# A pre-norm transformer layer with experts: a four-place scratch, weight loads in pieces, a re-timed chain, and products of zeros in fourteen pairs

## The chip, the cores and the metric

The kernel runs on the 8 cores of one Trainium2 chip, each core on its own share of the batch and with no traffic between cores. The metric is device microseconds of the slowest core. "Pair" below means two consecutive slots of the attention (one step of every engine's main loop), and the pairs are numbered from 0.

## The reference

One layer on x of 32 sequences of 256 rows of 128 numbers, 4 sequences to a core:

```python
x = x + attention(layernorm(x))      # 16 heads of 8; relative position terms on keys and on values
x = x + experts(layernorm(x))        # 8 experts of 256, the best two of each row by a gate

# attention, per head:
score = q @ k.T / sqrt(8) + q . rel_emb_k[clip(j - i, -64, 64) + 64]
attn  = softmax(score)
ctx   = attn @ v + sum_j attn[i, j] * rel_emb_v[clip(j - i, -64, 64) + 64]
out   = ctx @ W_out + b_out

# experts, per row: all eight are computed, two weights are not zero
mult  = silu(x @ w0[n]) * (x @ w1[n])
out   = sum_n weight[n] * (mult @ wo[n])
```

## The kernel before

A core's 4 sequences give 8 windows of 128 query rows, and each window 8 slots of two heads: `NS` = 64 slots, 32 pairs. Every engine has its own instruction list, written out in program order; engines meet only through semaphores.

In a pair, for slots s and s+1, TensorE (PE) runs `scores_and_logits` (L547: the scores of s and s+1, and the relative logits of the slots s+6 and s+7, eight products that lie beside each other in the array), then `transposes(s-2)` and `transposes(s-1)` (L578: the probabilities of the pair before, into the bank PT), and in some pairs `value_products` (L593) or `context` (L612). VectorE (DVE) runs `head_logits(s)` (L975: score plus bias, with the row minimum), copies logits out (`take_logits`, L967), runs `head_logits(s+1)`, and ends some pairs with `own_rows` (L989), which reads what `value_products` wrote. ScalarE (ACT) copies logits (`take_logits`, L816), runs `exps(s)` (L824), copies the transposed probabilities of the pair before out of PT (`take_pT(s-2)`, L832), then `exps(s+1)` and `take_pT(s-1)`. `transposes(s-1)` waits until `take_pT(s-2)` has emptied PT (L581).

The relative logits must be shifted by a row's number. They go out to a DRAM scratch `lscr` and come back with another pitch: SyncE (SP) issues `store_logits(q)` (L299) and, one pair later, `load_bias(q)` (L308), three pairs ahead of `head_logits` that adds it. The scratch has two places for each half of a sequence, so `store_logits(q)` waits until `load_bias(q-2)` has landed (L304). A border of the scratch, which holds zeros, is written once per place (L295, L326). SP's list is in order: a store that waits holds back all that stands behind it.

The tables `PRE` and `POST` (L46) say at which half slot each step of a "chain" runs: normalising and projecting the next sequence (PRE), and for a finished sequence the context, the output projection, the second norm and the gate (POST). Each engine's function `chain(hs)` looks them up, four times in a pair. Most chain steps go through one bank, LX, one after another.

From slot 28 (`FFN_SLOT`, pair 14) on, every slot also holds half an expert: `hidden` (L632, six products) on PE, `tanh` on ACT, `silu` and `gated` on DVE, and `output` (L654). The pairs 0 to 13 hold no expert. After the last slot the rest of the experts runs alone. The expert weights `w0` and `w1` are loaded with one DMA each (L336), split into two parts by GpSimd (POOL, `split`, L400), and `wo` comes with one DMA (L339).

`keep_busy` (L669) runs products of zeros whose result nobody reads; the kernel before has 9 at the very start and 10 behind the first projection (`BUSY`, L57, L675, L680).

## Time and profile before

| what | value |
|---|---|
| median of 3 runs | 290.47 us (289.38 to 291.13) |
| the profiled execution | 292.25 us |
| its span, slowest core (core 1) | 290.4 us |
| spans of the 8 cores | 282.1 to 290.4 us |
| mean granted TensorE clock of the cores | 0.853 (core 1) to 0.891 |
| busy share of core 1 | PE 80%, DVE 61%, ACT 49%, POOL 15% |

The span of core 1 falls into five stretches, cut where `head_logits` of a pair begins on DVE: the start (0 to 25.89 us), pairs 0 to 13 without experts (to 123.99 us), pairs 14 and 15 (to 139.54 us), pairs 16 to 30 with experts (to 236.85 us), and from pair 31 on the end, nearly all experts. A granted clock of 1.00 is 2.4 GHz and 0.50 is 1.2 GHz; a mean between them is a stretch that held some of each. PE's busy time is the union of its instructions, whose ends are modelled, so a PE that is busy all the time need not be at its peak.

### The profile page before, as it was taken

The numbers are of one execution on the slowest core, as the hardware profiler recorded it, in microseconds if no ns is written. First come the engines' busy times: TensorE is split into PE (matmuls) and PEld (weight loads), VectorE is DVE, ScalarE is ACT, GpSimd is POOL, SyncE is SP. The second block draws the span as 40 slices with busy tenths as digits, with TensorE's granted clock in tenths as the row PEclk, the third lists the DMA queues.
The fourth block names the chain that finished last, engine by engine and source line by source line (L and its number), as shares of the span: only waits on it lengthen the run. The fifth ranks groups of instructions, "written<-read, shape, count | busy, mean of one in ns | idle before, by whom it ended". The sixth has DMA issues, their size and how long they took to land.

```text
span 290.4 us, 6767 instructions; the slowest of 8 cores (282.1 to 290.4 us)
## 1 busy us (share of the span) xinstructions
PE 232.0 (80%) x2513; PEld 199.3 (69%) x2513; DVE 177.8 (61%) x599; ACT 141.4 (49%) x299; POOL 43.3 (15%) x63
## 2 busy tenths in 40 slices
PE   4751585687676778888799889888988998997995
PEld 1331363577465556778789879687987887897994
DVE  2552442424535565465786889667778955758985
ACT  1233465444645765254666775575675564122220
POOL 6050378630011102000111020000002000002000
PEclk9595555557977955597999999999999999999999
DMA  6637967673367333343334334543655000000000
GB/s 158 213 121 182 226 209 201 211 204 110 111 158 204 112 111 109 108 111 111 109 93 128 110 110 111 131 131 108 160 147 165 0 20 3 2 0 3 20 0 18
DMA packets 42016, 32.97 MB, mean 113 GB/s; under 512 B 1792, under 2 KB 41088, under 8 KB 41856
## 3 DMA queue, kind: packets, MB, share of 16 engines
q1 hardware_dynamic: 41552, 32.01, 39.6%
q10 hardware_dynamic: 432, 0.53, 0.9%
q8 instruction: 20, 0.33, 0.5%
q14 instruction: 12, 0.10, 0.1%
HBM read 18.38 MB, written 14.17 MB: 112 GB/s over the span
## 4 chain that ended last, share of the span: by engine, by line
PE 61%; DVE 15%; issue 9%; DMA 6%; ACT 5%; SPq 1%; POOL 1%; DVEq 0%; ACTq 0%; POOLq 0%
PE gx_b L606 10%; PE pt_b L589 9%; PE gx_b L664 6%; PE gx_b L623 6%; DVE sneg L984 4%; PE h_b L649 4%; DMA bias<-lscr 3%; ACT pT L843 3%; PE sa_b L538 3%; PE h_b L651 3%; PE h_b L650 3%; PE gx_b L626 3%; PE rb_b L664 2%; DMA mown<-ek_win 2%; ACT prob L829 2%
## 5 line engine op out<-in xcount | busy, mean ns | idle before, releaser
L829 ACT ACTIVATE prob<-sneg,nmax 128x256 f32<-128x256 f32 x128 | 57.9, 502 | 21.5 <-DVE nmax L984 21.4
L589 PE MATMUL pt_b<-small_sb,prob 128*128 128x128 f32 x256 | 47.0, 315 | 14.1 <-ACT pT L843 13.9
L984 DVE CUSTOM_DVE_ANT_0 sneg<-sa_b,bias 128x256 f32<-128x256 f32 x64 | 24.5, 420 | 42.1 <-PE sa_b L538 31.7
L589 PEld LDWEIGHTS pt_b<-small_sb,prob 128*128 128x128 f32 x256 | 34.5, 163 | 19.8 <-ACT prob L829 12.6
L843 ACT ACTIVATE pT<-pt_b 128x512 f32<-128x512 f32 x64 | 37.8, 591 | 20.8 <-PE pt_b L589 20.4
L995 DVE TENSOR_TENSOR mown<-gx_b,own 128x1024 f32<-128x1024 f32 x16 | 19.6, 1224 | 29.9 <-PE gx_b L606 29.9
L606 PE MATMUL gx_b<-pT,evt 128*64 128x128 f32 x384 | 32.0, 331 | 3.9 <-ACT pT L843 2.3
L649 PE MATMUL h_b<-xw_hi,w_hi 128*128 128x256 f32 x104 | 34.0, 327 | 0.1
L606 PEld LDWEIGHTS gx_b<-pT,evt 128*64 128x64 f32 x384 | 27.6, 170 | 7.7 <-issue 6.8
L651 PE MATMUL h_b<-xw_hi,w_lo 128*128 128x256 f32 x104 | 29.3, 282 | 0.0
L650 PE MATMUL h_b<-xw_lo,w_hi 128*128 128x256 f32 x104 | 29.2, 281 | 0.0
L664 PE MATMUL gx_b<-wo_sb,ffn 128*128 128x128 f32 x200 | 27.5, 282 | 0.5 <-DVE mown L995 0.4
L538 PE MATMUL sa_b<-qk 32*128 32x256 f32 x64 | 18.6, 372 | 11.1 <-DVE nmax L984 6.9
L664 PEld LDWEIGHTS gx_b<-wo_sb,ffn 128*128 128x128 f32 x200 | 25.2, 197 | 0.9 <-DVE mown L995 0.9
L984 DVE CUSTOM_DVE_ANT_0 sneg<-sb_b,bias 128x256 f32<-128x256 f32 x64 | 24.3, 417 | 0.0
L538 PEld LDWEIGHTS sa_b<-qk 32*128 32x128 f32 x64 | 11.3, 218 | 18.3 <-issue 11.2
L649 PEld LDWEIGHTS h_b<-xw_hi,w_hi 128*128 128x128 f32 x104 | 19.8, 190 | 3.1 <-DVE ffn L1065 0.4
L623 PE MATMUL gx_b<-pT,val 128*32 128x128 f32 x512 | 21.4, 288 | 0.4 <-DVE resid L1083 0.4
L850 ACT ACTIVATE ffn<-h_b 128x512 f32<-128x512 f32 x26 | 15.4, 591 | 10.2 <-PE h_b L651 10.2
L1083 DVE SCALAR_TENSOR_TENSOR resid<-gx_b,wf,resid 128x128 f32<-128x128 f32 x50 | 15.1, 343 | 8.0 <-PE gx_b L664 8.0
L650 PEld LDWEIGHTS h_b<-xw_lo,w_hi 128*128 128x128 f32 x104 | 19.9, 191 | 0.0
L651 PEld LDWEIGHTS h_b<-xw_hi,w_lo 128*128 128x128 f32 x104 | 19.6, 189 | 0.0
(154 smaller groups left out, 467.0 us busy)
## 6 DMA issues: line engine op xcount, KB each, us to landing
lscr<-lrow SPq DMA_DIRECT2D x32, 384.0 KB, 3.3
bias<-lscr SPq DMA_DIRECT2D x32, 384.0 KB, 4.6
lscr<-pT SPq DMA_DIRECT2D x4, 256.0 KB, 5.2
pT<-vscr SPq DMA_DIRECT2D x1, 1024.0 KB, 6.2
ffn<-w SPq DMA_DIRECT2D x1, 1024.0 KB, 10.8
wo_sb<-w SPq DMA_DIRECT2D x1, 1024.0 KB, 8.8
resid<-x SPq DMA_DIRECT2D x4, 128.0 KB, 3.6
out<-resid SPq DMA_DIRECT2D x4, 128.0 KB, 2.8
```

Source lines behind the costliest of these rows:

```text
L538: return mm(SCORE[s % 2][:, S * i:S * i + S], qk[rows, b % 2, g, 0, P * c:P * c + P], qk[rows, b % 2, g, 1, :], start=True, stop=True)
L589: last = tr(PT[:, S * kc + P * i:S * kc + P * i + P], prob[:, s % 4, i, P * kc:P * kc + P], ident)
L606: last = mm(GX[64 * par:64 * par + 64, P * a:P * a + P], evt[:, c, at, :], pT[:, w % 2, kc, :, 8 * t:8 * t + 8], start=(k == 0), stop=(k = ...
L623: mm(GX[32 * m:32 * m + 32, P * g:P * g + P], val[:, b % 2, kc, 4 * g + m, :], pT[:, w % 2, kc, 4 * g + m, :], start=(kc == 0), stop=False)
L649: mm(o_m, w01_hi[:, i, e, cols], xw_hi[:, b % 2, :], start=True, stop=False)
L650: mm(o_m, w01_hi[:, i, e, cols], xw_lo[:, b % 2, :], start=False, stop=False)
L651: last = mm(o_m, w01_lo[:, i, e, cols], xw_hi[:, b % 2, :], start=False, stop=True)
L664: last = mm(OUTB[k][:, D * c:D * c + D], act_of[j % RING][:, S * m + P * c:S * m + P * c + P], wo_sb[:, e, m, :], start=(m == 0), stop=(m ...
L829: f(prob[:, s % 4, i, :], sneg[:, s % 2, i, :], ACT.Exp, bias=nmax[:, s % 2, i:i + 1], scale=-1.0).then_inc(s_exp, 1)
L843: f(pT[:, w % 2, :, h0:h0 + 5:4, :], PT[:, :].rearrange("p (c h q) -> p c h q", c=NC, h=2), ACT.Copy).then_inc(s_pt, 1)
L984: V.tensor_tensor_reduce(out=sneg[:, s % 2, i, :], in0=SCORE[s % 2][:, S * i:S * i + S], in1=bias[:, q % 4, 2 * (s % 2) + i, col:col + S], ...
L995: V.tensor_tensor(mown[:, 4 * half:4 * half + 4, :, :].rearrange("p a h (e q) -> p (a h) e q", e=2), GX[:, :].rearrange("p (k q) -> p k q" ...
```

## The change

- The scratch `lscr` has four places for each half; `store_logits(q)` waits for the load of four stores back, from the ninth store on.
- The borders of eight places are written instead of four, one DMA each: four ahead of the loop, the other four in the first four pairs.
- `w0`, `w1` and `wo` come in four DMAs each of 256 KB, one per pair from pair 0, 4 and 9 on; POOL splits one piece per pair.
- `PRE` and `POST` have other numbers: ROWS_T, PROJECT and HI_LO come later by a slot to a slot and a half, NORM earlier by half a slot, VALUES earlier by seven slots; OUT_PROJ to WEIGHTS come later by half a slot to a slot.
- ACT runs `take_pT` ahead of `exps` in both halves of a pair.
- DVE runs `own_rows` behind the first `head_logits` of the next pair, no longer at the end of its own.
- PE runs eight products of zeros (128x512, bf16, into the bank H0) in each of the pairs 0 to 13: four at the pair's start, two ahead of each `transposes`. The zeros have an SBUF tile of their own.

```diff
-PRE = {"SUMS": (-16, 0), "NORM": (-14, 1), "ROWS_T": (-13, 0), "PROJECT": (-12, 0), "HI_LO": (-12, 1),
-       "STACK0": (-8, 0), "STACK1": (-8, 0), "STACK2": (-6, 0), "STACK3": (-4, 0), "VALUES": (-2, 0)}
-POST = {"CX0": (14, 0), "CX1": (22, 0), "CN_T": (23, 0), "OUT_PROJ": (24, 0), "NORM2": (25, 0), "XS": (25, 1),
-        "GATE": (26, 0), "GATE_SUM": (27, 0), "WEIGHTS": (27, 1)}
+PRE = {"SUMS": (-16, 0), "NORM": (-14, 0), "ROWS_T": (-12, 0), "PROJECT": (-11, 0), "HI_LO": (-10, 0),
+       "STACK0": (-8, 0), "STACK1": (-8, 0), "STACK2": (-6, 0), "STACK3": (-4, 0), "VALUES": (-9, 0)}
+POST = {"CX0": (14, 0), "CX1": (22, 0), "CN_T": (23, 0), "OUT_PROJ": (24, 1), "NORM2": (25, 1), "XS": (26, 1),
+        "GATE": (27, 0), "GATE_SUM": (28, 0), "WEIGHTS": (28, 1)}
...
-W_SLOT = (1, 4)
-SPLIT_SLOT = (5, 10)
-WO_SLOT = 16
+
+W_SLOT = (0, 8)
+SPLIT_SLOT = (4, 12)
+WO_SLOT = 18
...
+FILL = {s_: (4,2,2) for s_ in range(0, FFN_SLOT, 2)}
...
-        zeros = zeros_f.bitcast(BF16)[:, 0:512]
+        zeros_sb = sb("zeros_sb", [P, 512], BF16)
+        zeros = zeros_sb[:, :]
...
-        lscr = nc.dram_tensor("lscr", [NC, 2, P, 4, PITCH], F32, kind="Internal").ap()
+        lscr = nc.dram_tensor("lscr", [NC, 4, P, 4, PITCH], F32, kind="Internal").ap()
...
-                if q >= 2:
-                    sp.wait_ge(s_br[(q - 2) % 4], 16 * ((q - 2) // 4 + 1))
+                if q >= 8:
+                    sp.wait_ge(s_br[q % 4], 16 * (q // 4 - 1))
...
-            for i in range(2):
-                sp.dma_start(lscr[1, i, :, :, 0:P], zv).then_inc(s_lm[1], 16)
-
...
+                if slot in (0, 2, 4, 6):
+                    margin(1, slot // 2)
+                for i in range(2):
+                    k = (slot - W_SLOT[i]) // 2
+                    if slot % 2 == 0 and 0 <= k < 4:
+                        sp.dma_start(raw_w[i][:, 512 * k:512 * k + 512].rearrange("p (n h) -> p n h", n=2),
+                                     (w0, w1)[i].rearrange("n e h -> e n h")[:, 2 * k:2 * k + 2, :]
+                                     ).then_inc(s_raw[4 * i + k], 16)
...
             for slot in range(0, SLOTS, 2):
+                fill = FILL.get(slot, (0, 0, 0))
+                keep_busy(fill[0], H0)
                 scores_and_logits(slot)
...
                 chain(2 * slot)
+                keep_busy(fill[1], H0)
                 if 2 <= slot < NS + 2:
                     transposes(slot - 2)
...
                 chain(2 * slot + 2)
+                keep_busy(fill[2], H0)
                 if 2 <= slot < NS + 2:
                     transposes(slot - 1)
...
-                if slot < NS:
-                    exps(slot)
...
                 chain(2 * slot)
                 if 2 <= slot < NS + 2:
                     take_pT(slot - 2)
+                if slot < NS:
+                    exps(slot)
...
                 if slot < NS:
                     head_logits(slot)
+                for half in EV.get(slot - 1, []):
+                    own_rows(*half)
...
-                for half in EV.get(slot + 1, []):
-                    own_rows(*half)
```

The order on PE in pair 3 (slots 6 and 7), before: `sb_b` and `h_b<-ek,qk` are the last two of the eight products of `scores_and_logits`, `pt_b` the transposes, and the last row opens pair 4.

```order
L538 MATMUL sb_b<-qk 128x256
L531 MATMUL h_b<-ek,qk 128x192
L589 MATMUL pt_b<-small_sb,prob 128x128 [waits s_pt,s_exp]
L589 MATMUL pt_b<-small_sb,prob 128x128 x3
L589 MATMUL pt_b<-small_sb,prob 128x128 [waits s_pt,s_exp]
L589 MATMUL pt_b<-small_sb,prob 128x128 x3
L538 MATMUL sa_b<-qk 128x256 [waits s_stk3,s_la,s_ld,s_ttr]
```

And the same place of the changed kernel, where `h_b<-zeros_sb` is a product of zeros and `lx_b<-wqkv_sb,xnT` the projection of the values.

```order
L555 MATMUL sb_b<-qk 128x256
L548 MATMUL h_b<-ek,qk 128x192
L688 MATMUL h_b<-zeros_sb 128x512 x2
L606 MATMUL pt_b<-small_sb,prob 128x128 [waits s_pt,s_exp]
L606 MATMUL pt_b<-small_sb,prob 128x128 x3
L539 MATMUL lx_b<-wqkv_sb,xnT 128x128 [waits s_qk32]
L539 MATMUL lx_b<-wqkv_sb,xnT 128x128
L688 MATMUL h_b<-zeros_sb 128x512 x2
L606 MATMUL pt_b<-small_sb,prob 128x128 [waits s_pt,s_exp]
L606 MATMUL pt_b<-small_sb,prob 128x128 x3
L688 MATMUL h_b<-zeros_sb 128x512 x4
```

Two products of zeros now stand ahead of each group of transposes and four ahead of the next pair's scores; the values of sequence 1 have come forward from pair 7.

The order on ACT in pair 4 (slots 8 and 9), before: `lrow` is the copy of logits, `qk` that of a projected stack, `prob` the exps, `pT` the copy of transposed probabilities.

```order
L821 ACTIVATE lrow<-h1_b 128x384
L814 ACTIVATE qk<-lx_b 128x512
L829 ACTIVATE prob<-sneg,nmax 128x256 x2
L843 ACTIVATE pT<-pt_b 128x2x2x128
L829 ACTIVATE prob<-sneg,nmax 128x256 x2
L843 ACTIVATE pT<-pt_b 128x2x2x128
```

And in the changed kernel.

```order
L843 ACTIVATE lrow<-h1_b 128x384
L836 ACTIVATE qk<-lx_b 128x512
L867 ACTIVATE pT<-pt_b 128x2x2x128
L851 ACTIVATE prob<-sneg,nmax 128x256 x2
L867 ACTIVATE pT<-pt_b 128x2x2x128
L851 ACTIVATE prob<-sneg,nmax 128x256 x2
```

The copy, which frees the bank PT for the next transposes, no longer stands behind two exps, and the exps now stand behind the copy. This holds for all 32 pairs, also those with experts.

The order on SP around pair 0, before: `lscr<-lrow` is a store of logits, `bias<-lscr` a load, `lscr<-pT` the border of zeros, `ffn<-w` the load of `w0`; `s_br` is the landing of a load.

```order
L306 DMA lscr<-lrow 512x1x192 [waits s_br0,s_la,s_ld]
L324 DMA resid<-x 128x2x128
L326 DMA lscr<-pT 512x1x128 x2
L306 DMA lscr<-lrow 512x1x192 [waits s_br1,s_la,s_ld]
L317 DMA bias<-lscr 128x4x192 [waits s_lw0]
L336 DMA ffn<-w 128x8x256
L306 DMA lscr<-lrow 512x1x192 [waits s_br2,s_la,s_ld]
```

And in the changed kernel.

```order
L316 DMA lscr<-lrow 512x1x192 [waits s_la,s_ld]
L334 DMA resid<-x 128x2x128
L316 DMA lscr<-lrow 512x1x192 [waits s_la,s_ld]
L327 DMA bias<-lscr 128x4x192 [waits s_lm0_1,s_lw2]
L302 DMA lscr<-pT 512x1x128
L346 DMA ffn<-w 128x2x256
L316 DMA lscr<-lrow 512x1x192 [waits s_la,s_ld]
```

The stores no longer wait for a load (`s_br` is gone here), and the borders and the weights stand one piece per pair behind the load.

## Rows read from the trace of the kernel before

**Rows 1.** The page: span of the slowest core and of all.

```profile
span 290.4 us, 6767 instructions; the slowest of 8 cores (282.1 to 290.4 us)
```

**Rows 2.** The page's 40 slices of 7.26 us: PE's busy share, granted clock.

```profile
PE   4751585687676778888799889888988998997995
...
PEclk9595555557977955597999999999999999999999
```

**Rows 3.** Windows of core 1: stretch, length, busy us (instructions), clock, DMA.

```profile
core 1: us, PE busy (x) PEld busy (x) DVE busy (x) ACT busy (x) POOL busy (x), PEclk, DMA share, GB/s
...
25.89:123.99 98.10, 69.75 (x627) 55.46 (x627) 45.80 (x181) 51.31 (x111) 25.95 (x29) 0.64 0.58 161
30.63:37.10 6.47, 3.49 (x19) 2.67 (x19) 2.95 (x14) 3.44 (x8) 3.28 (x4) 0.50 0.96 210
73.72:79.01 5.29, 2.76 (x24) 2.00 (x24) 2.82 (x13) 3.26 (x8) 0.00 (x0) 1.00 0.51 144
94.25:100.15 5.90, 4.56 (x114) 3.70 (x112) 2.71 (x12) 3.70 (x8) 1.28 (x1) 1.00 0.47 134
...
123.99:139.54 15.55, 12.88 (x170) 11.52 (x169) 8.60 (x29) 7.84 (x17) 0.00 (x0) 0.89 0.37 104
139.54:236.85 97.31, 89.18 (x1168) 80.53 (x1167) 76.97 (x266) 61.56 (x134) 6.26 (x10) 1.00 0.42 114
...
236.85:290.40 53.55, 47.32 (x488) 45.18 (x488) 37.37 (x100) 14.93 (x29) 1.65 (x3) 1.00 0.02 6
```

**Rows 4.** Windows of all cores, 190 to 290 us: core 6, lowest clock.

```profile
190.00:290.00 100.00, 86.41 (x1004) 80.45 (x1004) 68.57 (x207) 38.70 (x81) 3.32 (x6) 0.97 0.16 45
```

**Rows 5.** Timeline of PE: four products of zeros early in a burst, four late.

```profile
11.66 1.91 PE L671 MATMUL pt_b<-pT 128*128 128x512 bf16 x4
...
14.22 1.04 PE L671 MATMUL pt_b<-pT 128*128 128x512 bf16 x4
```

**Rows 6.** Waits, 25.9 to 124 us: who, for whom; us, times, longest.

```profile
DVE mown L995 <- PE gx_b L606: 21.8, 6, 5.3
...
PE pt_b L589 <- ACT pT L843: 13.9, 11, 3.9
...
PE sa_b L538 <- DVE nmax L984: 6.9, 1, 6.9
...
DVE sneg L984 <- issue: 5.4, 1, 5.4
```

**Rows 7.** Timeline of pair 10: start, us; in brackets idle before, releaser.

```profile
94.77 0.91 ACT L829 ACTIVATE prob<-sneg,nmax 128x256 f32<-128x256 f32 x2 [0.66 <-DVE nmax L984]
95.58 0.57 ACT L843 ACTIVATE pT<-pt_b 128x512 f32<-128x512 f32 x1
...
94.39 0.60 PE L589 MATMUL pt_b<-small_sb,prob 128*128 128x128 f32 x4
96.30 0.63 PE L589 MATMUL pt_b<-small_sb,prob 128*128 128x128 f32 x4 [1.31 <-ACT pT L843]
```

**Rows 8.** Waits of SP's queue, whole span.

```profile
SPq L304 <- DMA bias<-lscr: 63.7, 15, 5.6
...
SPq L297 <- DMA vscr<-small: 4.0, 1, 4.0
```

**Rows 9.** DMA issues: KB each, median us from issue to landing.

```profile
lscr<-lrow SPq DMA_DIRECT2D x32, 384.0 KB, 3.3
bias<-lscr SPq DMA_DIRECT2D x32, 384.0 KB, 4.6
```

**Rows 10.** Timeline, DVE in pair 0: the sums of sequence 1.

```profile
29.95 0.49 DVE L930 BATCH_NORM_STATS2 stat<-resid 128x6 f32<-128x128 f32 x2 [2.12 <-DMA resid<-x]
```

**Rows 11.** Timeline of pair 24, with an expert: exps, tanh, silu.

```profile
193.57 0.91 ACT L829 ACTIVATE prob<-sneg,nmax 128x256 f32<-128x256 f32 x2
...
194.94 0.59 ACT L850 ACTIVATE ffn<-h_b 128x512 f32<-128x512 f32 x1
...
195.87 0.67 DVE L1065 SCALAR_TENSOR_TENSOR ffn<-ffn,h_b 128x512 f32<-128x512 f32 x1
```

More of the change, by code:

```diff
@@ L242, in layer_program @@
         s_ld, s_la = sem("s_ld"), sem("s_la")
-        s_lw = [sem(f"s_lw{i}") for i in range(2)]
+        s_lw = [sem(f"s_lw{i}") for i in range(4)]
         s_br = [sem(f"s_br{i}") for i in range(4)]
@@ L292, in _, with margin @@
             zv = zeros_f.rearrange("p (h m) -> p h m", h=4)
-            sp.wait_ge(s_zero, 1)
-            for i in range(2):
-                sp.dma_start(lscr[0, i, :, :, WIN:PITCH], zv).then_inc(s_lm[0], 16)
+            sp.wait_ge(s_zero, 2)
+            def margin(c, k):
+                cols = (slice(WIN, PITCH), slice(0, P))[c]
+                sp.dma_start(lscr[c, k, :, :, cols], zv).then_inc(s_lm[c][k // 2], 16)
+            for k in range(4):
+                margin(0, k)
             sp.wait_ge(s_vscr, 48)
@@ L324, in _ @@
             sp.dma_start(resid[:, 1, :, :], x_v[1]).then_inc(s_x[1], 16)
-            for i in range(2):
-                sp.dma_start(lscr[1, i, :, :, 0:P], zv).then_inc(s_lm[1], 16)
             for slot in range(SLOTS):
@@ L350, in _ @@
         def _(gp_):
+            gp_.memset(zeros, 0.0).then_inc(s_zero, 1)
             gp_.memset(zeros_f, 0.0).then_inc(s_zero, 1)
@@ L439, in _ @@
                 for i in range(2):
-                    if SPLIT_SLOT[i] <= slot < SPLIT_SLOT[i] + 4:
-                        split(i, slot - SPLIT_SLOT[i])
+                    k = (slot - SPLIT_SLOT[i]) // 2
+                    if slot % 2 == 0 and 0 <= k < 4:
+                        split(i, k)
         @block.tensor
@@ L667, in output, with keep_busy @@
                 taken.append((s_add, 2 * j + 2))
-            def keep_busy(times):
+            def keep_busy(times, o=PT):
                 for _ in range(times):
-                    mm(PT[:, :], zeros[:, 0:P], zeros[:, :], start=True, stop=True)
+                    mm(o[:, :], zeros[:, 0:P], zeros[:, :], start=True, stop=True)
             pe.wait_ge(s_zero, 1)
@@ L840, in take_pT @@
                     act.wait_ge(s_far_ps, 2)
-                    act.wait_ge(s_lm[1], 32)
+                    for c in range(NC):
+                        for i in range(2):
+                            act.wait_ge(s_lm[c][i], 32)
                 h0 = heads_of(n)[0]
@@ L911, in _ @@
                 chain(2 * slot + 1)
-                if slot < NS:
-                    exps(slot + 1)
                 chain(2 * slot + 2)
@@ L916, in _ @@
                     take_pT(slot - 1)
+                if slot < NS:
+                    exps(slot + 1)
                 chain(2 * slot + 3)
```

41 lines of the change are left out of this document (21 added, 20 removed).

## The prediction

> **What bounds the kernel now.** I read the 40 slices first, then the stretches, then the waits of the longest stretch, then one of its pairs. The 290.4 us of core 1 [rows 1] hold a granted clock that lies at half or between the levels in most slices up to the 19th, and at 9 (full) in the rest [rows 2]. The windows cut this by stage [rows 3]: pairs 0 to 13 take 98.10 us, 7.0 us a pair, at a mean clock of 0.64, with PE busy 69.75 us, DVE 45.80 and ACT 51.31. Pairs 16 to 30 take 97.31 us with the experts' work on top, at a clock of 1.00 and PE busy 89.18 us, which is 0.92 of the time. So the pairs without experts are no cheaper than those with: they run slowly because PE has too little to do, falls to 1.2 GHz, and then needs long for the little. Two pairs of that stage that were at 2.4 GHz throughout show it: 5.29 us with PE busy 2.76, and 5.90 us with PE busy 4.56 [rows 3], 5.6 us on average against 7.0.
>
> What the stage waits for at full clock shows in pair 10 [rows 7]. The second group of transposes starts 1.31 us late. The first group ended at 94.99, but ACT was in two exps (94.77 to 95.68), so the copy that frees the bank ran from 95.58 on only. Over the stage this wait is 13.9 us in 11 times [rows 6]. DVE's 21.8 us in front of `own_rows` are idle time of an engine that is not the bound, except where the next `head_logits` stands behind it.
>
> **The change part by part.**
> *Products of zeros.* Four late in an early burst take 1.04 us, four early 1.91 us [rows 5]. Taking the last one's own tail off (the difference of three starts to the next) I estimate 0.216 us each at 2.4 GHz and 0.427 at 1.2. Eight in a pair are 1.73 us, in 14 pairs 24.2 us of PE; at 1.2 GHz they would be 47.8. The same rows show that a burst of zeros takes the clock up: 1.91 became 1.04 within it, so zeros count as work. PE's work in the stage, as busy time by mean clock, is 69.75 x 0.64 = 44.6 us at 2.4 GHz. Nearest bounds are 14 x 2.76 = 39 and 14 x 4.56 = 64; I take 46, near the first, as the busy and slow pairs are the same ones. With zeros that is 70 us.
>
> How much of the stage is then PE? With experts it is 0.92 [rows 3]; without, 0.77 and 0.52 in the two pairs at full clock. I take 0.87, near the first: in pair 10 nearly all of PE's idle 1.34 us was the wait for the copy, and the swap on ACT and the two products ahead of the transposes fill most of that. 70 / 0.87 = 80.5 us. The first pairs still begin at 1.2 GHz, because PE idles while the first bias comes in (it waits 6.9 us [rows 6], which no zeros fill, as those of pair 0 run before that wait). One pair's zeros (1.7 us more) and one pair's work (3.49 us busy at 0.50, half of it lost, 1.7) cost 3.5 us there [rows 3]. So 84 us in place of 98: **-14 us**.
>
> On the clock, a rule speaks against a denser PE. From 190 to 290 us the lowest mean clock of the eight cores is 0.97, with PE busy 86 of 100 us [rows 4]. The Trainium skill, "TensorE: Matmul & The Clock Gate", Part 1, says that a die is held at 13/16 of the clock once three of its cores run dense products of data that is not constant, and that all-zero operands don't trip this. Were it to act on the last 150 us, PE's 89.18 + 47.32 us of work there would be an estimated 31 us longer by that page's figure; the trace shows no sign of it.
>
> *Pairs 14 and 15.* They take 15.55 us, part of it at half clock (mean 0.89), PE busy 12.88 us [rows 3]. If they are entered at full clock, 12.88 x 0.89 / 0.92 = 12.5 us: **-3 us**.
>
> *Four places.* SP stands 63.7 us in 15 waits for a load to land before a store [rows 8], and a store and a load are 3.3 and 4.6 us from issue to landing [rows 9]. A store is then tied to the load issued a pair before, so a pair can't be shorter than 4.6 us plus two issues, about 5.8. Without it the logits have two pairs for 7.9 us, 4 us a pair. That lifts a floor which lies at the very pair length forecast (84 / 14 = 6.0), so I count no gain of its own; it is a condition of the 84. It also lets the load of sequence 1 go out before the first bias has landed: DVE stood 2.12 us for it [rows 10], at most 2 us more to gain, kept for the range.
> *Weights in pieces, more borders.* SP issues nine more loads and four more borders, some 0.6 us each, behind the load of a pair and ahead of the next store; SP's idle time hides them. They answer the worst delay in the stage, 5.4 us in which DVE waited for a bias behind a whole weight [rows 6]: 0 to 5.4 us, inside the 84. The two borders that come earlier at the start lie in SP's 4.0 us wait [rows 8]. The wait of the first piece of `wo` for POOL's last split holds SP behind that pair's load, and the next store is due a pair later: nothing. If that cover fails, one pair is late by some 4 us.
> *Copy ahead of exps, with experts.* Here PE puts `hidden` between the scores and the first transposes. The copy waits for those, so the exps, formerly in that gap (193.57), follow it and push the tanh from 194.94 by up to 0.9 us. But silu started at 195.87, 0.34 us after the tanh had ended, because DVE was busy [rows 11]. So up to 0.6 us of silu a pair, and DVE has 20 us of idle time in the 97.31 [rows 3]. Bounds for 15 pairs: -2 to +8 us; I take 0.
> *`own_rows` later, chain moved.* Each is the same instructions in another place. The 1.23 us no longer hold up the first `head_logits`, but the logits' copy and the second; the chain's steps have more room. Bounds -3 to +2 us, taken as 0. The end (53.55 us) has the same work; the last sequence's xs comes a pair later, with an `output` and a `hidden` between it and its reader.
>
> Sum: -14 - 3 = -17 us on the execution of 292.25 us (290.4 us of span and 1.85 around it). The median, 290.47, lies 1.8 us below that execution; the same -17 from it gives **273.5 us**.
>
> **The rivals.**
> *The zeros stand on the path.* PE is in order, so zeros also delay work that was ready. If all 1.73 us of a pair add to the 5.6 us of a full-clock pair, the stage is 14 x 7.33 = 102.6 us: +4.5, less 3 for pairs 14 and 15, 292 us. For it: four of the eight stand ahead of the scores, which start each pair's chain over DVE and ACT. Against: DVE and ACT have 45.80 and 51.31 us of work in a stage of 84, so they can run late. Half of it gives 280 us.
> *The clock does not hold.* The slower side. If a pair still has a gap that drops the clock, the zeros cost double. With 70 us of work, 0.87 busy, the stage is 70 / (0.87 x clock): it equals today's 98.1 us at a mean clock of 0.82, and at today's 0.64 it is 126 us, 316 us in all. For it: in the stage the clock rose and fell several times [rows 2]. Against: the burst of zeros [rows 5] and the pairs with experts, which at 0.92 never fell.
> *The exps come too late with experts.* 0.91 us in each of 17 pairs, all on the path: 15.5 us, 289 us. A third of it: 279.
> *More is gained than the sum says.* With 0.92 busy, 1 us at the start and all 2 us of the early load: 70 / 0.92 + 1 - 2 = 75 us, -23; with 3 from the chain, -26 - 3: 261 to 264 us.
> *DMA becomes the bound.* The stage moves 161 GB/s at a share of 0.58; in 84 us it would be 188 at 0.68, while one pair had 210 at 0.96 [rows 3]. If transfers then hold the stage at 0.96, it lasts 98.1 x 0.58 / 0.96 = 59 us: not a bound, but latencies grow; 2 or 3 us.
> *A denser chip has its clock lowered* in the last 150 us, by the lowest stretch seen [rows 4] 3%, 4 us: 278.
>
> **How the numbers follow.** Forecast 0.52 (own range 268 to 280); more gained 0.20; zeros on the path, half or all, 0.11; exps late 0.06; clock not held 0.05; DMA or a lowered clock 0.06. Range 262 to 286: it holds the first two, most of the halves of the third and fourth, and leaves out some 0.15. A difference under 0.5% (1.45 us) can't be told from none. Slower holds the clock rival and a part of the zeros' worst case, 0.06; the same 0.04; faster 0.90.
>
> **What would show it.** Right: a granted clock of 1.00 from about pair 2 on, the stage 80 to 88 us, PE busy 0.85 or more of it, the wait of the second transposes nearly gone, SP no longer waiting for loads in front of stores. Wrong: halves in the clock beyond pair 3, DVE and ACT waiting for scores while PE runs zeros, silu waiting for tanh in the pairs with experts by more than 0.5 us a pair.

## The result

The changed kernel takes 278.55 us (median of 4 runs, 276.92 to 279.06) against 290.54 us for the kernel before beside it (289.38 to 291.13). The ratio is 0.958, with a 95% interval of 0.954 to 0.962: 12.0 us faster. The forecast was 273.5 us, a gain of 17 us, with a range of 262 to 286. The direction and the range held; the size fell short, and, as the experiments show, so did the reason that was given for most of it.

In some executions, whatever the kernel, the cores of one die show a lower clock and the time is some per cent longer: the ratios and intervals in this document leave these out, the medians of the experiments hold them.

The profiled execution took 276.92 us, the lowest of its four; that of before took 292.25 us, 1.7 us above its median. So between the two traces 15.3 us are gone, where the medians differ by 12.0. First the page of the changed kernel: its span, the two lines of slices of 6.9 us (compare [rows 2]), and its costliest new group.

```profile
span 275.1 us, 7006 instructions; the slowest of 8 cores (271.3 to 275.1 us)
...
PE   4673898999897879979987988799889898998995
...
PEclk9599599999999997999999999999999999999998
...
L688 PE MATMUL h_b<-zeros_sb 128*128 128x512 bf16 x112 | 32.3, 394 | 0.0
```

The granted clock, which in before lay at 5 or 7 in 14 of the first 19 slices, now does so in five of them. By this picture the zeros did their work. The windows of core 7, the slowest, say what that was worth: start of pair 0 to start of pair 14 with all 14 pairs without experts, then pairs 14 and 15, 16 to 30, and the end (columns as in [rows 3]).

```profile
core 7: us, PE busy (x) PEld busy (x) DVE busy (x) ACT busy (x) POOL busy (x), PEclk, DMA share, GB/s
26.30:106.76 80.46, 71.06 (x728) 48.91 (x729) 45.40 (x173) 50.52 (x109) 26.29 (x29) 0.94 0.71 200
...
106.76:118.23 11.47, 10.62 (x169) 9.47 (x167) 10.66 (x36) 7.85 (x18) 0.00 (x0) 1.00 0.42 112
118.23:220.94 102.71, 90.40 (x1168) 80.75 (x1168) 77.97 (x268) 61.50 (x135) 6.22 (x10) 1.00 0.39 111
220.94:275.10 54.16, 47.51 (x488) 45.24 (x488) 37.45 (x100) 14.79 (x29) 1.66 (x3) 0.99 0.02 6
```

Against [rows 3]: pairs 0 to 13 from 98.10 to 80.46 us (-17.6), pairs 14 and 15 from 15.55 to 11.47 (-4.1), pairs 16 to 30 from 97.31 to 102.71 (**+5.4**), the end from 53.55 to 54.16 (+0.6), the start +0.4. Together -15.3. So the stage that the forecast put at 84 us is shorter than forecast, and a stage that it took as unchanged has lost 5.4 us at an unchanged clock of 1.00. This loss has its own rows. Waits of pairs 16 to 30, who for whom, us in all, times, longest:

```profile
PEld gx_b L681 <- DVE mown L1019: 5.4, 8, 0.9
...
PE gx_b L681 <- DVE mown L1019: 3.5, 7, 0.7
...
PEld gx_b L640 <- DVE resid L1107: 2.7, 2, 1.9
...
PE gx_b L640 <- DVE resid L1107: 2.2, 2, 1.6
...
DVE ffn L1089 <- ACT ffn L874: 1.8, 5, 0.4
```

The first two were 0.3 us of PEld in before: `output` (L681) writes the bank GX and waits until `own_rows` (`mown`, L1019) has read it. The next two are context products (L640) that wait for the experts' rows to be added (`resid`, L1107), 0.4 us of PE in before. The last is silu waiting for tanh, the place where the exps moved behind the copy were thought to hurt: 1.8 us over 15 pairs. The timeline of pair 30 (start, us; in brackets the idle time before and its releaser) shows both waits in one place:

```profile
213.50 1.22 DVE L1019 TENSOR_TENSOR mown<-gx_b,own 128x1024 f32<-128x1024 f32 x1
...
214.77 1.16 PE L681 MATMUL gx_b<-wo_sb,ffn 128*128 128x128 f32 x8 [0.65 <-DVE mown L1019]
...
215.32 0.17 DVE L1071 TENSOR_SCALAR gs<-ge 128x2 f32<-128x2 f32 x1
...
216.90 0.17 DVE L1085 TENSOR_TENSOR wf<-wa,wb 128x16 f32<-128x16 f32 x1
216.99 0.60 DVE L1107 SCALAR_TENSOR_TENSOR resid<-gx_b,wf,resid 128x128 f32<-128x128 f32 x2
...
217.64 0.65 PE L640 MATMUL gx_b<-pT,val 128*32 128x128 f32 x16 [0.56 <-DVE resid L1107]
```

DVE starts `own_rows` at 213.50, after the first `head_logits`; `output` can't begin before it ends at 214.72. Then DVE computes the gate's weights (215.32 to 217.07) ahead of adding the expert's rows (L1107), and the context products wait for that.

In pairs 0 to 13 the waits that the forecast named are gone or small: of [rows 6], DVE's 21.8 us for `mown` have no row any more, and PE's 13.9 us for the copy `pT` are 2.1. Not all of the latter is the order's: the zeros ahead of the transposes fill a part of it, as experiments 2 and 12 show (6.3 us with the zeros in the old order, 6.6 with the new order and no zeros).

```profile
PE sa_b L555 <- DVE nmax L1008: 5.5, 1, 5.5
DVE sneg L1008 <- DMA bias<-lscr: 5.4, 1, 5.4
...
PE pt_b L606 <- ACT pT L867: 2.1, 6, 0.3
```

Pair 0's first bias is left (5.4 and 5.5 are one wait, seen from two engines). And DVE's wait for the scores has become the longest of the stage, 26.1 us in place of 17.6. First before, then after:

```profile
DVE sneg L984 <- PE sa_b L538: 17.6, 6, 5.1
...
DVE sneg L1008 <- PE sa_b L555: 26.1, 11, 4.0
```

On SP's queue no wait for a load stands ahead of a store (63.7 us in [rows 8]); stores now wait for the logits themselves:

```profile
SPq L314 <- ACT lrow L843: 82.5, 23, 5.6
...
SPq L316 <- DVE lrow L996: 33.4, 30, 3.3
```

### The profile page after: what moved, and what is told of

The parts are those of the page before. It is cut to its first block, busy times and chain, and to the rows that moved or that the text cites. A ratio compares the mean times of both kernels' runs of the same rounds, so it can differ in the third digit from the quotient of the medians.

```text
span 275.1 us, 7006 instructions; the slowest of 8 cores (271.3 to 275.1 us)
## 1 busy us (share of the span) xinstructions
PE 235.2 (85%) x2625; PEld 192.0 (70%) x2625; DVE 180.1 (65%) x599; ACT 140.4 (51%) x299; POOL 44.0 (16%) x64
## 4 chain that ended last, share of the span: by engine, by line
PE 71%; DVE 11%; ACT 6%; issue 5%; DMA 5%; DVEq 0%; SPq 0%; ACTq 0%
PE gx_b L623 9%; PE pt_b L606 9%; PE h_b L688 8%; PE gx_b L681 6%; PE gx_b L640 6%; PE h_b L666 4%; PE sa_b L555 4%; ACT pT L867 4%; DVE mown L1019 3%; PE h_b L668 3%; PE h_b L667 3%; PE gx_b L643 3%; PE rb_b L681 2%; DMA mown<-ek_win 2%; DMA bias<-lscr 2%
## 5 line engine op out<-in xcount | busy, mean ns | idle before, releaser
L606 PE MATMUL pt_b<-small_sb,prob 128*128 128x128 f32 x256 | 39.8, 279 | 2.1 <-ACT pT L867 2.1
L606 PEld LDWEIGHTS pt_b<-small_sb,prob 128*128 128x128 f32 x256 | 30.5, 144 | 10.2 <-issue 6.5
L688 PE MATMUL h_b<-zeros_sb 128*128 128x512 bf16 x112 | 32.3, 394 | 0.0
L623 PE MATMUL gx_b<-pT,evt 128*64 128x128 f32 x384 | 26.1, 287 | 6.1 <-ACT pT L867 4.7
L681 PE MATMUL gx_b<-wo_sb,ffn 128*128 128x128 f32 x200 | 27.4, 280 | 4.0 <-DVE mown L1019 4.0
L623 PEld LDWEIGHTS gx_b<-pT,evt 128*64 128x64 f32 x384 | 22.4, 143 | 9.2 <-issue 7.8
L681 PEld LDWEIGHTS gx_b<-wo_sb,ffn 128*128 128x128 f32 x200 | 24.3, 191 | 6.1 <-DVE mown L1019 6.0
L555 PE MATMUL sa_b<-qk 32*128 32x256 f32 x64 | 16.2, 332 | 8.7 <-DVE nmax L1008 5.5
L555 PEld LDWEIGHTS sa_b<-qk 32*128 32x128 f32 x64 | 9.6, 188 | 18.2 <-issue 12.1
L640 PE MATMUL gx_b<-pT,val 128*32 128x128 f32 x512 | 20.0, 274 | 2.2 <-DVE resid L1107 2.2
L874 ACT ACTIVATE ffn<-h_b 128x512 f32<-128x512 f32 x26 | 15.3, 587 | 12.5 <-PE h_b L668 12.5
L1019 DVE TENSOR_TENSOR mown<-gx_b,own 128x1024 f32<-128x1024 f32 x16 | 19.5, 1220 | 2.0 <-PE gx_b L623 2.0
```

Of the source, the lines that this page charges most:

```text
L555: return mm(SCORE[s % 2][:, S * i:S * i + S], qk[rows, b % 2, g, 0, P * c:P * c + P], qk[rows, b % 2, g, 1, :], start=True, stop=True)
L606: last = tr(PT[:, S * kc + P * i:S * kc + P * i + P], prob[:, s % 4, i, P * kc:P * kc + P], ident)
L623: last = mm(GX[64 * par:64 * par + 64, P * a:P * a + P], evt[:, c, at, :], pT[:, w % 2, kc, :, 8 * t:8 * t + 8], start=(k == 0), stop=(k = ...
L640: mm(GX[32 * m:32 * m + 32, P * g:P * g + P], val[:, b % 2, kc, 4 * g + m, :], pT[:, w % 2, kc, 4 * g + m, :], start=(kc == 0), stop=False)
L681: last = mm(OUTB[k][:, D * c:D * c + D], act_of[j % RING][:, S * m + P * c:S * m + P * c + P], wo_sb[:, e, m, :], start=(m == 0), stop=(m ...
L688: mm(o[:, :], zeros[:, 0:P], zeros[:, :], start=True, stop=True)
```

## The experiments

Theory at the start: the gain is the clock's, bought by the zeros; the order of instructions on ACT, DVE and in the chain gives little. Rival: the zeros cost PE what the clock returns, and the gain is the order's. Times are medians, with the ratio to the kernel before, run beside them, and its 95% interval; the kernel before took 290.61 us beside experiments 1 to 4, 290.99 beside 5 to 8, 291.16 beside 9 to 11 and 290.32 beside 12. The ratio of the changed kernel is 0.958 [0.954, 0.962]. The intervals of experiments 5, 7 and 8 hold this ratio and those of 3 and 4 touch its interval, so there a difference of 2 or 3 us to the changed kernel is not shown by the medians alone; it is read from the length of the stages on the eight cores.

**1. The changed kernel without the zeros.**

```
-FILL = {s_: (4,2,2) for s_ in range(0, FFN_SLOT, 2)}
+FILL = {}
```

> The changed kernel without its products of zeros; all other edits stay. Theory (the clock): the gain of the pairs without experts is the zeros'. Without them the granted clock in pairs 0 to 13 falls back to 0.6 to 0.75 and the stage lasts 92 to 99 us (changed kernel 80.5, before 98.1), the whole kernel 288 to 296 us. Rival (the order): the scratch, the copy ahead of the exps and the chain gave the gain, and the zeros cost time on the path: the stage lasts 75 to 82 us, the kernel 272 to 280 us.

278.69 us, 0.963 [0.956, 0.970]: the same as with the zeros (278.55). The clock fell as the theory said, and the time did not follow. Windows of its slowest core, pairs 0 to 13:

```profile
26.78:106.04 79.26, 61.01 (x628) 49.31 (x629) 45.48 (x173) 50.14 (x109) 26.17 (x29) 0.75 0.75 204
```

0.75 instead of 0.94, PE busy 61.01 us instead of 71.06, and the stage is 79.26 us instead of 80.46. As the reason of the whole gain the clock has fallen; the rival's range holds.

**2. The kernel before with the zeros alone** (same places and counts as in the change).

```
             for slot in range(0, SLOTS, 2):
+                fill = FILL.get(slot, (0, 0, 0))
+                keep_busy(fill[0], H0)
                 scores_and_logits(slot)
...
                 chain(2 * slot)
+                keep_busy(fill[1], H0)
...
                 chain(2 * slot + 2)
+                keep_busy(fill[2], H0)
```

> The kernel before with the products of zeros alone (and their own tile), in the same three places of the pairs 0 to 13. Theory (the clock): the clock in the stage rises to 0.85 to 0.95 and the stage takes 82 to 90 us, and since the pairs with experts keep their old order (97 us), the kernel takes 275 to 282 us, much like the changed kernel. Rival (the other edits are needed): the store that waits for a load holds a pair at about 5.8 us or more, PE still idles, the clock falls again, and the kernel takes 284 to 292 us.

289.78 us, 0.998 [0.994, 1.002]: no change. Windows of its slowest core, pairs 0 to 13:

```profile
26.77:124.21 97.44, 76.57 (x718) 51.17 (x730) 46.01 (x182) 51.55 (x111) 25.96 (x29) 0.86 0.59 161
```

A clock of 0.86 for one of 0.64, and 97.44 us for 98.10. This is not yet a clock without effect, as the zeros add work to PE while they raise it. On the four cores whose clock stood at 1.00 all through pairs 4 to 7, these took 26.3 to 26.4 us; on the other four, at 0.78 to 0.94, 28.4 to 31.1; in before they take 28.7 on the mean, at 0.67. DVE's wait for the bank that `own_rows` reads is still among the longest of that stretch, and PE's wait for the copy is down from 13.9 to 6.3 us:

```profile
DVE mown L1004 <- PE gx_b L610: 14.8, 5, 4.2
...
PE pt_b L593 <- ACT pT L852: 6.3, 8, 3.2
```

**3 and 4. Undo one order edit each**: `own_rows` back to the end of a pair's code on DVE (own_back), and the steps of POST at their old numbers (post_back).

```
                 if slot < NS:
                     head_logits(slot)
-                for half in EV.get(slot - 1, []):
-                    own_rows(*half)
...
                 chain(2 * slot + 3)
+                for half in EV.get(slot + 1, []):
+                    own_rows(*half)
```

> The changed kernel with own_rows back at the end of its own pair. Theory: with experts, output(j) in the bank GX waits for own_rows, which now stands behind a head_logits; undone, PE's wait of 3.5 us in pairs 16 to 30 goes and these pairs take 98 to 100 us (changed kernel 102.7), the kernel 2 to 4 us less (274 to 277). Rival (the exps behind the copy make the pairs with experts slow): no more than 1 us of difference.

276.44 us, 0.949 [0.944, 0.955]: 2.1 below the changed kernel. On seven of its cores pairs 16 to 30 take 98.9 to 99.0 us at clock 1.00, against 102.7 in after; the wait of `output` for `mown` has no row there any more. Pairs 0 to 13 are 2.2 us longer on the mean of the cores. There DVE's wait in front of `own_rows` is back, on all eight cores (9.0 to 11.7 us in the stage); on the slowest, from 26 to 106 us:

```profile
DVE mown L1019 <- PE gx_b L623: 7.9, 4, 2.8
```

> The changed kernel with the numbers of POST as before (OUT_PROJ to WEIGHTS half a slot to a slot earlier). Theory: the gate's weights leave the pairs with a context (pairs 22 and 30, 9.2 and 8.1 us), where add_expert and then the context waited behind them, and PE's 1.5 us wait for xs in pair 13, after which the clock fell, goes: 2 to 4 us less (274.5 to 276.5). Rival: the steps of the earlier numbers wait for each other as before in pairs 12, 20 and 28, and the kernel takes the same or up to 3 us more.

281.43 us, 0.967 [0.962, 0.973]: 2.9 above the changed kernel, so the expectation of a gain fell. Pairs 16 to 30 take 101.5 us at clock 1.00, 1.2 less than in after, but pairs 0 to 13 take 81.5 on the mean of the cores, 2.3 more.

**5 and 6. Undo one of the transfers' edits each**: two places of scratch (with the store's old wait for a load), and the weights whole, in their old slots.

```
-                if q >= 8:
-                    sp.wait_ge(s_br[q % 4], 16 * (q // 4 - 1))
+                if q >= 2:
+                    sp.wait_ge(s_br[(q - 2) % 4], 16 * ((q - 2) // 4 + 1))
```

> The changed kernel with two scratch places for each half, as before: a store waits again for the load of two stores back, and four borders are written; all else stays, the zeros too. Theory (after the two runs without and with the zeros alone): the stage without experts was held by the chain of transfers and waits, and the four places carry most of the gain there: the stage takes 86 to 94 us (changed kernel 80.5), the kernel 284 to 290 us, SP waits for loads again by 40 us or more. Rival (the order on the engines carries it): the stage takes 79 to 83 us and the kernel 277 to 280 us.

281.30 us, 0.973 [0.954, 0.991]: 2.8 us above after, between the two expectations. Pairs 0 to 13 take 81.5 us on the mean of the cores, 2.3 more than in after, and pairs 0 to 3 hold all of it. SP's wait for loads is back:

```profile
SPq L314 <- DMA bias<-lscr: 70.8, 20, 5.8
```

```
-W_SLOT = (0, 8)
-SPLIT_SLOT = (4, 12)
-WO_SLOT = 18
+W_SLOT = (1, 4)
+SPLIT_SLOT = (5, 10)
+WO_SLOT = 16
```

> The changed kernel with w0, w1 and wo in one DMA each, at the slots of before, and the splits on POOL as before. Theory: a whole weight stands ahead of the stores and loads of one pair; in pairs 0 to 7 that costs 3 to 6 us (the changed kernel takes 40 to 41 us there), the kernel takes 281 to 285 us. Rival: with four places a load is never late by more than the pairs it has in hand, no difference over 1 us.

286.37 us, 0.994 [0.987, 1.000]: 7.8 us above after, more than expected. Windows of its slowest core, pairs 0 to 7:

```profile
26.45:74.43 47.98, 38.16 (x357) 25.11 (x358) 24.28 (x88) 27.58 (x59) 21.41 (x22) 0.89 0.77 206
```

And the same pairs of the changed kernel:

```profile
26.30:67.09 40.79, 36.69 (x357) 24.48 (x358) 24.28 (x88) 27.35 (x59) 18.03 (x18) 0.92 0.83 237
```

The same work of DVE and ACT, 7.2 us longer. The trace shows where: the biases issued at 32.62 and 46.51 us, each behind a whole weight that was still under way, took 9.9 and 9.8 us to land, and `head_logits` of pairs 3 and 5 began 0.12 us after them. In the same pairs of the changed kernel a bias takes 4.2 to 7.3 us.

**7. The exps ahead of the copy again**, in all pairs.

```
+                if slot < NS:
+                    exps(slot)
                 if slot == CONST_SLOT:
...
                     take_pT(slot - 2)
-                if slot < NS:
-                    exps(slot)
```

> The changed kernel with the exps ahead of the copy in both halves of every pair, as before. Theory: without experts PE's wait for the copy comes back (2.1 us in the changed kernel, 13.9 before), and the stage takes 2 to 6 us more than 80.5; with experts the order makes no difference over 1 us (102.7 us). Kernel 280 to 285 us. Rival (the exps come too late with experts): pairs 16 to 30 take 99 us or less, and the kernel 275 to 279 us.

280.18 us, 0.970 [0.952, 0.988]. Pairs 0 to 13 take 82.9 us on the mean of the cores instead of 79.2; pairs 16 to 30 101.85 instead of 102.71, the end 53.7 instead of 54.2. The window of pairs 16 to 30, slowest core:

```profile
121.53:223.38 101.85, 90.15 (x1167) 80.68 (x1167) 77.43 (x267) 62.16 (x134) 6.26 (x10) 1.00 0.40 112
```

So, with the zeros in place, the copy ahead of the exps is worth 3.7 us where there are no experts and costs 0.9 + 0.5 where there are.

**8. Half the zeros**, (2,1,1) a pair in place of (4,2,2).

> The changed kernel with half the zeros: two ahead of the scores and one ahead of each group of transposes, four in a pair. Theory (zeros stand on the path at full clock as much as they earn): where the clock stays at 1.00 the pairs 8 to 11, 24.8 us on every core of the changed kernel, take 21 to 22.5 us, since 4 x 4 x 0.216 = 3.5 us of PE go; the clock holds in some pairs and falls in others, 0.80 to 0.92 in the stage, and the kernel takes 274 to 279 us. Rival (the zeros lie in idle time): pairs 8 to 11 stay within 0.7 us of 24.8, and with a lower clock the kernel takes 279 us or more.

275.17 us, 0.953 [0.938, 0.967], 3.4 us below after. Of the numbers of zeros tried four a pair has the shortest stage: pairs 0 to 13 take 74.9 us on the mean of the cores, 79.2 with eight and 77.0 with none. Pairs 8 to 11 hold the price of a zero, as the changed kernel runs them at a clock of 1.00 with eight and with four. Their windows on the slowest core, first the kernel before:

```profile
79.00:104.64 25.64, 18.17 (x224) 14.81 (x226) 12.40 (x48) 14.87 (x33) 2.96 (x4) 0.83 0.56 152
```

The kernel before with the zeros alone:

```profile
82.89:108.67 25.78, 20.88 (x252) 14.39 (x257) 12.59 (x49) 14.95 (x32) 2.95 (x4) 1.00 0.56 157
```

The changed kernel:

```profile
67.09:92.01 24.92, 21.92 (x260) 14.99 (x261) 12.82 (x50) 14.87 (x33) 6.60 (x8) 1.00 0.66 186
```

The changed kernel with half its zeros:

```profile
68.65:90.91 22.26, 18.56 (x244) 13.34 (x245) 12.82 (x49) 14.76 (x33) 6.60 (x8) 1.00 0.75 194
```

And without zeros:

```profile
67.30:89.99 22.69, 17.05 (x225) 13.81 (x226) 12.82 (x49) 14.07 (x32) 6.60 (x8) 0.87 0.75 202
```

From the changed kernel to the one with half its zeros 16 products are gone, 16 x 0.216 = 3.5 us of PE by the forecast's estimate, and 2.7 us of time: of these second four zeros in a pair three quarters of the length lie on the path (on every core the four pairs take 24.8 to 24.9 us with eight and 22.0 to 22.3 with four). The first four cost nothing on balance: 22.69 us without, at a clock of 0.87, and 22.26 with them, at 1.00. In the old order the four pairs go from 25.64 us at 0.83 to 25.78 at 1.00 with eight zeros a pair: what the clock gives back, the zeros take.

**9 and 12. The two halves of the change by themselves, both without zeros.** First the transfers alone (four places, weights in pieces, early load; order as before), then the order alone (two places, whole weights).

> The kernel before with the transfers' part of the change alone: four scratch places, their borders, and the weights in four DMAs each with the splits to match. No zeros, old tables, old order on ACT and DVE. Theory (transfers carried the gain): the pairs 0 to 7 take 42 to 45 us on the slowest core (before 53, changed kernel 41), the pairs 16 to 30 keep 97.3 us, and the kernel takes 276 to 282 us: the whole gain of the change or nearly. Rival (the parts need each other): PE's wait for the copy behind the exps and the low clock hold the stage at 90 us or more, and the kernel takes 284 to 290 us.

289.08 us, 0.987 [0.980, 0.994], as the rival had it. The gain lies in pairs 0 to 3; the rest of the stage runs as in before. The window of pairs 0 to 13, slowest core:

```profile
26.76:121.05 94.29, 69.65 (x627) 54.42 (x628) 45.88 (x181) 51.13 (x111) 26.18 (x29) 0.65 0.69 173
```

Its waits in that stretch, the same two as in [rows 6]:

```profile
DVE mown L1019 <- PE gx_b L623: 21.1, 6, 5.0
...
PE pt_b L606 <- ACT pT L867: 10.3, 12, 1.8
```

> The order's part of the change alone: the tables, the copy ahead of the exps, own_rows later; two scratch places, whole weights at the old slots, no zeros. Measured so far: transfers alone 289.1, zeros alone 289.8, transfers and order 278.7 without zeros. Theory (transfers and order need each other): the pairs 0 to 7 stay held by the weights and the scratch, 50 us or more on the slowest core, the pairs with experts cost 5 us more, and the kernel takes 286 to 294 us: no gain. Rival (the order alone carries it): the stage takes 82 to 86 us and the kernel 279 to 284 us.

280.23 us, 0.966 [0.960, 0.972]. The expectation that order and transfers need each other fell: the order alone gives 10.1 of the 12 us. (It also issues two of the borders in the first two pairs, as the changed kernel does.) Windows of its slowest core, pairs 0 to 13 and 16 to 30:

```profile
27.09:108.01 80.92, 59.48 (x628) 47.87 (x629) 45.37 (x174) 50.05 (x109) 26.02 (x29) 0.76 0.67 188
120.06:224.28 104.22, 91.91 (x1167) 82.25 (x1167) 78.07 (x267) 61.42 (x135) 6.22 (x10) 0.98 0.38 107
```

Its wait for the copy in pairs 0 to 13; DVE's wait for the bank that `own_rows` reads has no row:

```profile
PE pt_b L599 <- ACT pT L859: 6.6, 8, 1.4
```

A single core of a single execution wanders by a few us in this stage, so the comparison is best made with the mean of the eight cores of each profiled execution. Cut at the first `head_logits` of a pair on DVE, length in us and, in brackets, granted clock:

| | pairs 0-3 | 4-7 | 8-11 | 12-13 | 0-13 | 14-15 | 16-30 | end |
|---|---|---|---|---|---|---|---|---|
| before | 23.2 | 28.7 | 25.4 | 17.7 | 94.9 (0.68) | 14.0 | 97.3 | 53.8 |
| zeros alone | 23.4 | 27.8 | 25.8 | 16.1 | 93.2 (0.91) | 12.6 | 97.3 | 54.2 |
| transfers alone | 18.7 | 28.1 | 26.6 | 18.1 | 91.5 (0.68) | 13.9 | 97.3 | 53.6 |
| order alone | 21.5 | 22.7 | 21.9 | 14.0 | 80.1 (0.78) | 11.6 | 103.3 | 54.2 |
| order + transfers | 18.4 | 22.5 | 22.6 | 13.5 | 77.0 (0.79) | 11.5 | 103.6 | 54.2 |
| after (all) | 17.7 | 22.8 | 24.9 | 13.8 | 79.2 (0.96) | 11.5 | 103.5 | 54.2 |
| after, half zeros | 18.4 | 20.8 | 22.2 | 13.5 | 74.9 (0.91) | 11.5 | 103.3 | 54.2 |

Read by differences: the order gives -14.8 us in pairs 0 to 13, -2.4 in 14 and 15, and takes 6.0 back with experts. The transfers give another 3.1 to 3.4, all in pairs 0 to 3. The eight zeros add 2.2 us to the mean of pairs 0 to 13. That the median doesn't show this 2.2 is in good part the slowest core's doing: without zeros the cores spread from 73.5 to 79.3 us in this stage, with them from 77.9 to 80.5.

What the clock itself is worth shows where the cores of one execution, with the same instructions, stood at different clocks: the lengths go with it. In us, clock in brackets:

| | cores at a lower clock | cores at 1.00 |
|---|---|---|
| before, pairs 14-15 | 15.2 to 15.6 (0.89) | 12.6 to 12.7 |
| order alone, pairs 12-13 | 16.4 and 17.3 (0.54, 0.51); 13.3 (0.87) | 11.7 |
| half zeros, pairs 4-7 | 22.1 to 22.3 (0.85) | 19.5 to 21.0 |

So the low clock has a price of its own (32 products of pair 13 shown below take 3.52 us at 0.53, and 1.97 at full clock), though not the 14.8 us: in pairs 4 to 7 the order takes 6.0 us off with the clock at 0.71, after 0.67.

**10 and 11. The pieces put together.** First each order where it pays: half the zeros, and from pair 14 on `own_rows` and the exps in their old places.

```
-FILL = {s_: (4,2,2) for s_ in range(0, FFN_SLOT, 2)}
+FILL = {s_: (2,1,1) for s_ in range(0, FFN_SLOT, 2)}
...
+                if FFN_SLOT <= slot < NS:
+                    exps(slot)
                 chain(2 * slot)
...
-                for half in EV.get(slot - 1, []):
+                for half in EV.get(slot - 1, []) if slot - 2 < FFN_SLOT else []:
                     own_rows(*half)
...
+                for half in EV.get(slot + 1, []) if slot >= FFN_SLOT else []:
+                    own_rows(*half)
```

> The changed kernel with four zeros a pair (2, 1, 1), own_rows at the end of its own pair and the exps ahead of the copy from pair 14 on. If the terms measured one by one add up (half the zeros -3.4, own_rows back with experts -3.8, the exps first with experts -0.9 and -0.5 at the end), it takes 269 to 272 us. Rival: without own_rows behind it the exps' order costs nothing or gains nothing, 271 to 273 us.

269.76 us, 0.928 [0.922, 0.934], as expected. Pairs 16 to 30 take 98.3 us on the mean; 102.7 less 3.8 and 0.9 from experiments 3 and 7 would be 98.0.

The second adds to this the chain's steps at numbers of their own.

```
-..."XS": (26, 1),
-        "GATE": (27, 0), "GATE_SUM": (28, 0), "WEIGHTS": (28, 1)}
+..."XS": (26, 0),
+        "GATE": (27, 0), "GATE_SUM": (29, 0), "WEIGHTS": (29, 1)}
```

This was aimed at two rows of after. One is the wait of the context products for `resid` shown above; the other a gap in pair 13 (timeline of PE in after):

```profile
99.37 0.38 PE L770 MATMUL lx_b<-small_sb,cn 128*128 128x128 f32 x2
101.28 0.61 PE L777 MATMUL lx_b<-small_sb,xs 128*128 128x8 f32 x4 [1.53 <-ACT xs L908]
...
102.71 3.52 PE L623 MATMUL gx_b<-pT,evt 128*64 128x128 f32 x32
```

A window around it:

```profile
98.14:106.76 8.62, 7.09 (x64) 5.83 (x63) 4.09 (x19) 4.44 (x10) 0.72 (x1) 0.80 0.33 94
```

ACT's copy of `xs` stood behind two exps, PE idled 1.53 us, and the 32 products behind it took 3.52 us, at a mean clock of 0.53 (0.80 is that of the whole window; in a later pair of before the same 32 take 1.97 us at full clock). All eight cores have the idle time, but the clock fell on three of them: there pairs 12 and 13 take 14.8 us, on the others 13.1 to 13.2.

> The same with XS half a slot earlier and the gate's sum and weights a slot later (29 in place of 28), behind the add_expert of their pair. Theory: PE's wait for xs in pair 13 goes, and in pairs 22 and 30 add_expert and the context no longer stand behind 1.7 us of weights: 1.5 to 3 us less than the version without it, 267 to 270 us. Rival: the pair is bound by PE, no difference over 1 us.

265.85 us, 0.910 [0.905, 0.915], the best of all, 3.9 below experiment 10 where 1.5 to 3 were expected: 25.3 us below the kernel before and 12.7 below after's median. Windows of its slowest core, pairs 0 to 13 and 16 to 30:

```profile
26.83:104.31 77.48, 63.10 (x678) 45.22 (x679) 45.23 (x173) 50.14 (x109) 26.29 (x29) 0.89 0.77 206
115.78:210.58 94.80, 88.43 (x1168) 80.64 (x1167) 77.25 (x266) 60.79 (x134) 6.26 (x10) 1.00 0.45 120
```

In pairs 16 to 30 the context products' wait for `resid` is down to one row, and `output`'s wait for `mown` has none:

```profile
PEld gx_b L640 <- DVE resid L1111: 0.2, 1, 0.2
```

Pairs 16 to 30 are now 2.5 us shorter than in before, and pairs 12 and 13 take 11.8 us at a clock of 1.00 on all cores.

## Why the prediction came out as it did

**What bounds the kernel: wrong as the one reason.** The prediction read [rows 2, 3] as "they run slowly because PE has too little to do, falls to 1.2 GHz, and then needs long for the little". The rows are right, the "because" was not shown by them. Zeros alone lift the clock from 0.68 to 0.91 and take no more than 1.7 us off pairs 0 to 13, which fits that they cost nearly what the clock gives back; the order alone takes 14.8 us off at a clock of 0.78, 6.0 of them in pairs 4 to 7 at 0.71. There the low clock was in the main a sign that PE stood waiting for DVE and ACT, and they for it. In pairs 12 to 15 it was a cause as well, as the cores at different clocks show.

**Zeros, -14 us: the step that failed.** Its result is close (84 us forecast for pairs 0 to 13, 80.46 measured), but by luck: the zeros did not bring it. Taken out of the changed kernel, all eight give 2.2 us back on the mean of the cores, and half of them 4.3; added to the kernel before, they gain 1.7 (one execution each). PE's work was sized well: without the zeros it is 61.01 x 0.75 = 45.8 us for the 46 taken. But in this step "70 / 0.87 = 80.5 us" divided PE's work by a busy share, as if PE's work set the time. Half of it happened as written: the clock rose to 0.94 and PE's share to 71.06 / 80.46 = 0.88. But without zeros the same length comes at a share of 61.01 / 79.26 = 0.77, so the share was filled up, not the limit. The Trainium skill, "Perfetto Trace Analysis", section "Identifying the Most-Contended Engine", holds the busy time of products for a bad measure of how close TensorE is to its peak, and the busy share of the weight loads for a good one. These two runs fit that: PEld's share is 48.91 / 80.46 = 0.61 with and 49.31 / 79.26 = 0.62 without zeros, alike as the times are. The price of the zeros was known to the forecast: the rival "The zeros stand on the path" came true in part. The second four of a pair cost 4.3 us over pairs 0 to 13 (74.9 to 79.2), a third of their 12.1 us by the estimate of 0.216 each, and three quarters in pairs 8 to 11; the first four paid for themselves. The gain that hid this came from edits that had been put at nothing. The rival had a chance of 0.11.

**The signs named in advance could not tell the two apart.** Of those for "right", PE's share, the length of the stage, the wait of the second transposes and SP's queue all came, though the mechanism was another: they fit the order's gain as well. Of those for "wrong" came a half in the clock in pair 13, on three cores, and DVE's longer wait for the scores: on the mean of the cores 15.6 us in before, 20.6 without the zeros, 25.4 with them.

**Copy ahead of exps, `own_rows` later, chain moved: put at 0, or hidden in the 0.87.** Without experts the order edits together give 14.8 us in pairs 0 to 13. For `own_rows` and the chain the sum had "Each is the same instructions in another place", with bounds of -3 to +2 us, taken as 0; the copy without experts had no price, only a part in the choice of 0.87. The prediction had the two waits in hand, 13.9 us of PE for the copy and 21.8 of DVE in front of `own_rows` [rows 6]. It took the second for "idle time of an engine that is not the bound, except where the next `head_logits` stands behind it", and gave the exception no price.

That this second wait made the stage long is not shown. For it: what stands behind `own_rows` in DVE's queue is `head_logits`, on which exps, copy, transposes and the next scores hang; the row stays where the stage is long (21.1 us with the transfers, 14.8 with the zeros) and is gone where the order is new, zeros or not. Against it: with `own_rows` alone put back the wait returns (10.4 us on the mean of the cores) and the stage is only 2.2 us longer, pairs 4 to 11 not at all (47.8 us, 47.7 in after), while DVE's wait for the scores falls from 25.4 to 15.9 on the mean. There the eight zeros may hold those pairs; no run has `own_rows` put back without them.

With experts the same move costs 3.8 us, as `own_rows` is the reader of the bank that `output` needs next. The forecast named what is queued behind `own_rows` on DVE, but not who waits for the bank it reads. The steps of POST cost 1.2 us there.

**Which order edit carries the 14.8 is not settled.** With zeros in place, undoing one at a time costs in pairs 0 to 13 2.2 us (`own_rows`), 2.3 (POST) and 3.7 (copy ahead of exps), together 8.2. Pairs 4 to 7, where the order gave most, hardly answer: 22.9, 22.9 and 24.0 us against 22.8 in after and 28.7 in before. So the moved steps of PRE, which were not tried alone, are an open rival, as is that each of several edits would do most of it by itself; none was undone without zeros. The 2.2 and 2.3 are each a difference of two executions whose cores spread by 3 us and more.

**Copy ahead of exps, with experts: right.** Taken as 0 (bounds -2 to +8); measured, each against the changed kernel, 0.9 us and 0.5 at the end, silu's wait for tanh 1.8 us in all.

**Four places and pieces: the mechanism right, the size of the pieces off.** SP's wait went as described, and undone with zeros in place it costs 2.3 us of the stage. "0 to 5.4 us, inside the 84" for the pieces is 7.4 us of the stage with zeros (7.8 between the medians); without zeros both edits together give 3 us, all in pairs 0 to 3.

**Pairs 14 and 15, -3 us: right** in size (-4.1 on the slowest core, at a clock of 1.00 as assumed), but not through the clock alone: zeros alone give 12.6 us, at 1.00 on all cores, close to the 12.5 forecast, and the order without zeros 11.6.

**The clock with experts: right for the slowest core.** On it pairs 16 to 30 and the end stand at 1.00 and 0.99, and the 3% that the last rival took off the clock did not come. But four of the eight cores stand at 0.98 in pairs 16 to 30 and take 104.2 to 104.4 us there, 1.6 more than the rest; in before all eight stand at 1.00 and take 97.3 to 97.4. So some 0.8 us of what these pairs lost on the mean of the cores is the clock's.

So the total of -17 held two errors against each other. Between the traces, pairs 0 to 13 gained 3.6 us more than the 14 forecast, for the order's sake, pairs 14 and 15 1.1 more than 3, and 6.4 were lost where 0 stood (5.4 with experts, 0.6 at the end, 0.4 at the start): -15.3. That the medians differ by 12.0 only lies in the executions profiled, one above its median by 1.7 us, one below by 1.6.

## What to carry to other kernels

A low granted clock beside idle gaps can be the cause of a long stage or a sign of one, and here it was both. Before buying the clock with filler, test both alone: the filler without the other edits, and the other edits without the filler; and since filler costs time as it raises the clock, no change with filler alone is not yet a clock without effect. Signs that are to show a forecast right must be such that its rival would not bring them too. A moved instruction has two sets of dependants: what is queued behind it on its engine, and what waits for the bank that it reads; go through both, and do so for each stage of the program, since the place that is right without experts was wrong with them.
